# A graph layer with 32 experts: 44 unused products on TensorE ahead of the expert loop

## What was changed

After `extra_slots`, TensorE runs 30 products of a 128x128 matrix of ones with 512 fp16 columns of `w1s`, a weight tile of the graph layer. It then waits until all 25 scatters have landed, and runs 14 more. All 44 write the first bank of `d_ps`, which the first `down` overwrites; nothing reads what they wrote.

```diff
+                def stream(n):
+
+                    for _ in range(n):
+                        pe_.matmul(d_ps[:, 0, :], ones16[:], w1s[:, 0, 0, :], start=True, stop=True)
+
...
                 ranks(NB - 1)
                 extra_slots()
 
+                stream(30)
+                pe.wait_ge(s_disp, 16 * T)
+                stream(14)
                 turn(0)
                 turn(1)
                 up(0)
```

## The program it belongs to

```
x = x + gnn(layernorm(x), src, dst, ...)          # graph layer, batch norm
xf = layernorm(x)
idx = argmax(xf @ router_w.T + router_b, axis=-1) # one expert of 32 for each row
h   = relu(einsum('nd,ndh->nh', xf, W1[idx]) + b1[idx])
out = relu(einsum('nh,nhd->nd', h, W2[idx]) + b2[idx])
return x + out
```

## Baseline

| what | before |
|---|---|
| median of 3 runs | 491.83 us (491.74 to 493.93) |
| the profiled execution's own time | 494.27 us |
| its span in the profile | 492.7 us |
| TensorE products (PE) busy | 375.1 us, 76% of the span, 2605 instructions |
| VectorE (DVE) busy | 314.7 us, 64% |
| ScalarE (ACT) busy | 262.8 us, 53% |
| GpSimd (POOL) busy | 98.3 us, 20% |
| mean granted clock of TensorE | 0.845 of full speed |

### Its profile

One profiled execution on the slowest core, in us unless ns is written; L12 is line 12 of the kernel. 1 busy time (PEld: TensorE's weight loads), 2 busy tenths in 40 slices (PEclk: granted clock), 3 DMA queues, 4 the chain that ended last, 5 costly groups with the idle time before them and its releaser, 6 DMA issues. The chain is left out here.

```text
span 492.7 us, 8176 instructions
## 1 busy us (share of the span) xinstructions
PE 375.1 (76%) x2605; PEld 243.5 (49%) x2605; DVE 314.7 (64%) x698; ACT 262.8 (53%) x473; POOL 98.3 (20%) x116
## 2 busy tenths in 40 slices
PE   0025877999999999999499999147778139999960
PEld 0004555666666666665255555024445127777740
DVE  4699896866767577740369997646884315666640
ACT  1146784666566556650189999426843035555520
POOL 6740060000000000000000000020065703555551
PEclk9999997999999999999799999575998655555555
DMA  7799900000000000000351210000022250433110
GB/s 218 228 156 283 277 24 1 2 0 1 0 1 1 0 1 0 1 0 1 104 117 43 57 35 0 0 3 1 1 86 77 98 177 24 139 114 110 53 41 6
DMA packets 34174, 30.59 MB, mean 62 GB/s; under 512 B 12260, under 2 KB 30881, under 8 KB 34126
## 3 DMA queue, kind: packets, MB, share of 16 engines
q1 hardware_dynamic: 30372, 21.93, 17.8%
q0 software_dynamic: 3760, 8.13, 4.8%
HBM read 14.98 MB, written 16.58 MB: 64 GB/s over the span
## 5 line engine op out<-in xcount | busy, mean ns | idle before, releaser
L282 PE MATMUL h_ps<-at,xhl 128*128 (+1 forms) x800 | 149.4, 336 | 0.1
L321 ACT ACTIVATE at<-build_ps 128x500 f32 (+1 forms) x160 | 103.8, 730 | 63.4 <-PE build_ps L275 62.9
L282 PEld LDWEIGHTS h_ps<-at,xhl 128*128 (+1 forms) x800 | 75.9, 99 | 49.3 <-issue 2.9
L245 DVE TENSOR_TENSOR zoh<-iota,z 128x1008 f16<-128x1008 f16 x80 | 56.6, 708 | 44.9 <-PE build_ps L275 44.4
L275 PE MATMUL build_ps<-zoh,soh 128*128 128x126 f16 x640 | 54.2, 232 | 13.0 <-DVE soh L245 11.6
L275 PEld LDWEIGHTS build_ps<-zoh,soh 128*128 128x128 f16 x640 | 45.6, 104 | 25.5 <-DVE soh L245 11.5
L245 DVE TENSOR_TENSOR soh<-iota,slo 128x1024 f16<-128x1024 f16 x80 | 57.2, 715 | 0.0
L1302 POOL DMA_INDIRECT out_dram<-yT,hT x36 | 37.4, 1038 | 51.0 <-DVE yT L1709 45.2
L848 PE MATMUL up_ps<-hs,w1s 128*128 128x400 f16 x192 | 35.3, 343 | 6.9 <-DVE hs L938 6.9
L861 PE MATMUL down_ps<-hids,w2s 128*128 128x400 f16 x192 | 36.2, 348 | 0.0
L803 POOL MEMSET esq<- 128x7 f32 x1 | 0.1, 104 | 165.5 <-issue 165.5
(11 more groups left out here) (220 smaller groups left out, 573.9 us busy)
## 6 DMA issues: line engine op xcount, KB each, us to landing
by_expert<-nobody SPq DMA_DIRECT2D x2, 4144.0 KB, 25.7
hT<-by_expert SPq DMA_DIRECT2D x16, 259.0 KB, 3.1
xt<-in_x_dram SPq DMA_DIRECT2D x4, 640.0 KB, 5.9
xs<-in_L_ffn_W_dram SPq DMA_DIRECT2D x4, 512.0 KB
w<-in_L_gnn_W_dram SPq DMA_DIRECT2D x2, 512.0 KB, 7.6
out_dram<-yT,hT POOLq DMA_INDIRECT x36, 2.6
hT<-by_expert SPq DMA_DIRECT2D x4, 129.5 KB, 2.5
xt<-in_x_dram SPq DMA_DIRECT2D x1, 512.0 KB
```

The costliest lines, as they stand in the source:

```text
L245: dve.tensor_tensor(to[:, u].rearrange("p b (i two) -> p b i two", two=2), iota16[:, 0:n].rearrange("p (i two) -> p i two", two=2).unsquee ...
L282: last = pe_.matmul(self.h_ps[:, g % 2, k, 0:GN], xhl[:, bass.ds(t, 1), part, k * P:(k + 1) * P].rearrange("p a b -> p (a b)"), self.at[:, ...
L321: act_.activation(to.rearrange("p t (b r) -> p b t r", r=W), fr.rearrange("p b (t r) -> p b t r", r=W), ACT.Copy).then_inc(self.s_at, 1)
```

## Measured

Run time went down by 4.4%.

The changed kernel is faster: 474.73 us median of 4 runs (468.94 to 478.25), against 492.63 us for the kernel before beside it (491.74 to 493.93); ratio 0.956, 95% interval 0.9474 to 0.9647. The ratio rests on the two runs at the higher mean clocks (468.94 and 473.22 us, at 0.926 and 0.925); the other two took 476.23 and 478.25 us at 0.914 and 0.899, and the ratio of the medians is 474.73 / 492.63 = 0.964. The forecast was 470.5 us, range 466 to 480.

What follows compares the result with a forecast made beforehand. The prediction took TensorE at clock 0.50 to bound the expert loop, about 4.05 us a pair. At 2.8 us, 17 pairs save about 21 us and loop filling perhaps 1: 491.8 - 22 gives 470, stated as 470.5 us, range 466 to 480.

Steps and rivals of the forecast that it cites:

- TensorE as the limit before: In the expert loop, TensorE was busy throughout at granted clock 0.50, with a pair of pages taking about 4.05 us.
- The first 30 raise the clock: Ahead of the loop, the first 30 wide products were expected to raise the clock well within the gap of 15.99 us.
- The cost of those 14: Before the first turn at 401.90, the last 14 products end near 401.2 warm or 404.3 cold, adding at most about 2.4 us.
- The next limit and the pair's time: In the loop with the clock up: TensorE 2.05 us a pair, VectorE and GpSimd's stores 2.65 each; 2.8 taken with waiting.
- The sum: Over the whole kernel: 17 pairs save 1.25 us each, about 21 us; filling the loop perhaps 1 us; the end unchanged.
- that the upper level holds for all the pairs: In the expert loop, the raised clock was counted on throughout, at 2.8 us a pair, with 17 pairs saving about 21 us.
- The counter-case: Clock falls in first-page wait or loop: pairs stay 4.05 us, total 494 us; no own chance (within 0.5% 0.11, slower 0.06).

## Review

### Why the prediction was right, and where its size was off

**The main cause.** The expert loop, 18 pairs of pages, ran with TensorE at a granted clock of 0.50; the change has the clock up at the loop's first product, and the loop's limit passes from TensorE (4.07 us a pair) to GpSimd's two output stores (2.70 us a pair). In the profiled executions the stores take 48.6 us in place of 69.5. That it is the clock, and the clock at the moment of entry, two variants show. With the first 30 products alone the clock went up, fell in the idle time before the first pages, and the kernel took 494.46 us against 494.65 before it (ratio 0.9959 to 1.0019). With the wait and the last 14 alone the clock was 0.50 when they began and rose before they ended, and the kernel took 471.82 us, the whole gain (ratio 0.9502 to 0.9676). One of 28 runs of the kernel before, with no added product, took 474.84 us at a mean clock of 0.898, where the others had 491.74 to 497.57 us; that fits, but its trace was not kept, so when its clock rose is not shown.

**TensorE as the limit before: right.** It was put at about 4.05 us a pair and busy throughout at the lower level. The kernel with the first 30 alone stayed there, at 4.07 us a pair.

**The first 30 raise the clock: right, and not needed.** They had it up some 6 us after they began. But in the profiled execution of the changed kernel, too, it fell again soon after the last 14 had begun, and these raised it anew by themselves. In one of the four traced executions that ran both the 30 and the 14 it held. The cost of those 14 was foreseen as nothing to 2.4 us on the first turn; they took 4.88 us, between the 3.2 and 6.3 us expected at the two levels, and ended as the first pair of pages was ready, so next to nothing.

**The next limit and the pair's time: right for GpSimd, and off for the two engines behind it.** GpSimd's two stores with their issue gaps, and VectorE, were both put at 2.65 us, and 2.8 us was taken with some waiting. Measured: 2.70 us, with GpSimd storing back to back. With one store a pair left out a pair took 2.33 us, so GpSimd was the limit and VectorE and TensorE stood close behind. In that run VectorE was busy for 9.69 of 10 us, 2.26 us a pair, so its 2.65 us was too high; TensorE was full at 2.33 us, so its 2.05 us, half of the time at the lower level, was too low. Neither engine was the limit, so this cost nothing in the sum.

**The sum: right for an execution that keeps its clock.** About 21 us were expected from 17 pairs and 1 us from filling the loop, and the profiled execution shows 20.9 and 1.1 us, with the end unchanged at 10.6 us. That the first agrees so well is partly luck. Fifteen pairs saved more than the 1.25 us put down for each: from one pair's first store to the next's it was 4.06 us (15 steps from 412.56 to 473.53) and is 2.73 us (17 steps from 408.05 to 454.39). The last two steps before took only 3.21 and 3.08 us and saved less. The execution took 468.94 us; 3.4 us of its gain arose in the stages ahead of the change, in code that the change leaves as it was.

**The step that failed: that the upper level holds for all the pairs.** The single figure, 470.5 us, counted 2.8 us for every pair; the median was 474.73 us, about 4 us longer. Of its four runs two had the higher mean clocks (468.94 and 473.22 us at 0.926 and 0.925) and two lower ones (476.23 and 478.25 us at 0.914 and 0.899); only the first has a trace. In a repeat of the changed kernel (475.14 us) the clock fell a little past the middle of the loop, after a late page load had left TensorE busy for 0.28 and 0.55 us of two successive microseconds, and from there each pair took 4.07 us again: the stores took 54.4 us, 5.8 more than in the execution that kept its clock. The counter-case that the prediction named, the clock falling in the loop's narrow products, for 494 us, was thus taken as all or nothing. That trace shows it in part; by their times and mean clocks other runs had it in part too, and one as a whole (496.58 us at 0.853; its trace was not kept). With one more unused product in each pair the clock held to the end of the loop in the profiled execution, six runs lay between 469.69 and 472.85 us, and the median was 470.74 us, beside 475.40 us for the changed kernel.

Not settled: that the gap after the late load is what made the clock fall, and so by what the added product in each pair keeps it up. The order of events in the trace says so, but the execution that kept its clock also waited for loads, up to 1.47 us. The loads wait for stores to free one of eight buffers of two pages each; with half of the stores left out, ScalarE shows no wait for a load between 406 and 446 us, and in that one execution the clock stayed at 1.00 from 410 to 440 us.

The Trainium skill, page "TensorE: Matmul & The Clock Gate", section "Part 1: The HAM clock gate", says that "the default state is throttled, and activity releases the throttle". The added products agree: the granted clock went from 0.50 (386 to 388 us) to 0.98 (388 to 390 us) while they ran. The expert loop of the kernel before does not: busy 10.00 of 10 us, stretch after stretch, it stayed at 0.50 in 27 of 28 runs by their times; here the measurement decides.

### What to carry to other kernels

A stage in which TensorE looks fully busy at a granted clock of 0.50 may not be at its limit, as here; look at what runs just ahead of it, and try unused products that end where its first real product can start, not earlier: 14 there gave 4%, 30 a few microseconds sooner gave nothing. Before pricing it, work out the next engine's time per pass, since it takes over the pace, here GpSimd's stores at 2.70 us against TensorE's 4.07 us. And see from several runs whether the clock holds to the end: when the new limit leaves TensorE gaps, the gain can be lost midway, and an added product in each pass, hidden under that limit, can keep it.

### What the runs showed of the hardware

- The same loop had two paces that lasted. Entered at the lower level, it filled TensorE and stayed there in both traced executions (4.07 us a pair, clock 0.50). Entered at the upper one, TensorE was busy for 8 to 10 of 10 us at 1.00, and the clock stayed there in four of five traced executions (one of these four with a store less in each pair, one with a product more). In the fifth it fell and did not come back: from 434 us to the loop's end, about 22 us with TensorE full until 455, it was 0.50.
- Fourteen products of 512 columns on TensorE took 3.19 us with the clock at 1.00 throughout, and 4.88 us with both levels in turn; 30 of them took 9.43 us, the first part at 0.50.
- An indirect store occupied GpSimd for 0.98 to 1.50 us with 0.30 us to the next, 1.35 us in the mean over 36 at the upper level (48.6 / 36). In the kernel before, at 0.50, a pair's two took 0.98 and 1.08 us with the same 0.30 us between them.
